# Attention operands: latent heads rebuilt from parts stored once, one transfer for the rows of the maxima, chosen blocks loaded from SBUF

## The diff under test

Three things. In the latent stage (`mla_stage`) the three parts of queries and keys are stored to two DRAM tensors, heads 0 to 7 at the start of a batch (six DMAs of 256 KB) and heads 8 to 15 during head 0 (six more); heads 1 to 15 then load an operand with three DMAs a side (48, 32 and 16 partitions) in place of six, the query's with one part repeated by a broadcast, and the slots of queries and keys are exchanged. Head 0 is still loaded with six DMAs a side from SBUF. Heads 2 and 3 are loaded after the first two transfers of maxima, no longer ahead of them. In both stages the rows of the maxima go in one DMA, where the latent stage had two and the sparse stage four. In the sparse stage (`nsa_stage`) the DRAM tensor of the chosen blocks is gone: each head reads its 64 rows from the SBUF tile `mst`, and at the start of a batch the key operands and the first part of the query operands of four heads are loaded before the wait for the chosen blocks. `sp_first` takes a range of heads and replaces `sp_start`; the other hunks adapt semaphore counts.

```diff
@@ -678,22 +679,25 @@
     def sp_rows(self, buf):
         sp = self.sp
         sp.wait_ge(self.s["mT_ready"], self.sc["mT_ready"].next())
-        for r in range(2 * self.nb):
-            sp.dma_start(self.QT[buf][self.RM + r:self.RM + r + 1, :], self.mT[r * NT:(r + 1) * NT, :])\
-                .then_inc(self.s["rows_loaded"], 16)
-
-    def sp_start(self):
-        for n in range(self.QBUF):
+        sp.dma_start(self.QT[buf][self.RM:self.RM + 2 * self.nb, :], self.mT[:, :]).then_inc(self.s["rows_loaded"], 16)
+
+    def sp_first(self, lo, hi):
+        for n in range(lo, hi):
             if n < self.kbuf:
                 self.sp_k(n, n)
             self.sp_q(n, n // self.group, n)
 
-    def sp_heads(self):
+    def sp_heads(self, between=None):
+
         self.sp_rows(3)
         self.sp_rows(0)
+        if between:
+            between(-1)
         for h in range(self.NH):
             if h < self.NH - 1:
                 self.sp_rows((h + 1) % self.QBUF)
+            if between:
+                between(h)
             self.sc["P_ready"].n += self.LU
             if h < self.NH - self.QBUF:
                 self.sp.wait_ge(self.s["P_ready"], self.sc["P_ready"].base + self.sc["P_ready"].n)
...
@@ -835,18 +839,18 @@
                      self.mb[:, :, :, :].rearrange("p a b c -> p (a b c)"), self.ident[:, :]).then_inc(self.s["S_ready"], 1)
 
     def pe_max_head(self, g, first=False, wait=True):
-        self.pe_loaded(g)
+        self.pe_loaded(g, first)
         for n in range(self.NV):
             if n == self.MSLOT:
                 self.pe_max_turn(wait)
             self.pe_max_bank(g, n, n + (n >= self.MSLOT), first)
 
-    def pe_loaded(self, g):
+    def pe_loaded(self, g, first=False):
         q, k = f"q_loaded{g % self.QBUF}", f"k_loaded{g // self.group % self.kbuf}"
-        self.pe.wait_ge(self.s[q], self.pc[q].next(self.q_inc))
+        self.pe.wait_ge(self.s[q], self.pc[q].next(self.q_first if first else self.q_inc))
         self.pe.sem_inc(self.s["apart"], 1)
         if g % self.group == 0:
-            self.pe.wait_ge(self.s[k], self.pc[k].next(self.k_inc))
+            self.pe.wait_ge(self.s[k], self.pc[k].next(self.k_first if first else self.k_inc))
             self.pe.sem_inc(self.s["apart"], 1)
 
     def pe_probs(self, g, u, at):
...
@@ -2029,12 +2033,10 @@
         HEADS_END = A.LU * NH + 2
 
         def q_parts(h, k, dst):
-            return [(dst[0:6 * DH, :], QR[bass.ds(h, 1), :, :].rearrange("o r t -> (o r) t")),
-                    (dst[6 * DH:6 * DH + NB, :], MR[bass.ds(k, 1), :, :].rearrange("o r t -> (o r) t"))]
+            return [(dst[0:6 * DH, :], QR[h, :, :]), (dst[6 * DH:6 * DH + NB, :], mst[k % 2 * NB:(k % 2 + 1) * NB, k // 2, :])]
 
         def k_parts(k, buf):
-            src = KR[bass.ds(k, 1), :, :].rearrange("o r t -> (o r) t")
-            return [(A.KT[buf][0:6 * DH, :], src), (A.KW[buf][0:6 * DH, WIN:], src)]
+            return [(A.KT[buf][0:6 * DH, :], KR[k, :, :]), (A.KW[buf][0:6 * DH, WIN:], KR[k, :, :])]
 
         def cur(eng, *which):
             return [Cursor(eng, s[n]) for n in which]
...
@@ -2078,16 +2080,17 @@
                         for slot in slots:
                             sp.dma_start(KR[:, slot * DH:(slot + 1) * DH, :], KpT[a][:, :])\
                               .then_inc(s["parts_stored"], 16)
-                    for half in range(2):
-                        sp.wait_ge(s["pt_copied"], ptc.base + chosen_at((half + 1) * NT // 2 - 1) + 1)
-                        cols = slice(half * T // 2, (half + 1) * T // 2)
-                        sp.dma_start(MR.rearrange("(a e) r t -> (e r) a t", e=2)[:, :, cols], mst[:, :, cols])\
-                          .then_inc(s["mst_stored"], 16)
-                    ptc.next(5 * NT)
                     sp.wait_ge(s["parts_stored"], pst.next(18 * 16))
-                    sp.wait_ge(s["mst_stored"], mss.next(32))
                     sp.sem_inc(apart, 1)
-                    A.sp_start()
+                    for k in range(A.kbuf):
+                        A.sp_k(k, k)
+                    first = [q_parts(h, 0, A.QT[h]) for h in range(A.QBUF)]
+                    for h in range(A.QBUF):
+                        sp.dma_start(*first[h][0]).then_inc(A.s[f"q_loaded{h}"], 16)
+                    sp.wait_ge(s["pt_copied"], ptc.next(5 * NT))
+                    sp.sem_inc(apart, 1)
+                    for h in range(A.QBUF):
+                        sp.dma_start(*first[h][1]).then_inc(A.s[f"q_loaded{h}"], 16)
                     A.sp_heads()
                     sp.wait_ge(s["res"], res.next())
                     sp.sem_inc(apart, 1)
...
@@ -2709,31 +2713,36 @@
         mask = sb("mask", [P, 256], BF16)
         PS = ctx.enter_context(nc.psum_tensor("a_PS", [P, 8 * 512], F32))[:, :]
         A = Attention(nc, ctx, "a_", 96, 96, HD, NH, 1, 4, False,
-                      dict(ident=ident, identf=identf, mask=mask, PS=PS, kv=NH), 6, 6)
+                      dict(ident=ident, identf=identf, mask=mask, PS=PS, kv=NH), (6, 3), (6, 3))
         bank = A.bank
         rd = sb("rd", [P, 2, 4, NH, 1])
         parts = [(QpT, 0), (KpT, 0), (QpT, 1), (KpT, 1)]
         rest = [OT[:, 0, :], OT[:, 1, :], xnT[:, 0, :], xnT[:, 1, :]]
         names = ("const cdma root normed transposed xT_copied OT_ready OT_copied lat_ready lat_copied tok_ready kv_taken q_taken "
-                 "out_ready out_taken q_roped k_roped rT_ready cast rested prep0 prep1 mixed h_ready r_ready stored_h stored_r "
+                 "out_ready out_taken q_roped k_roped rT_ready cast rested prep0 prep1 parts0 parts1 mixed h_ready r_ready stored_h stored_r "
                  "zeroed x_loaded0 x_loaded1 x_loaded2 x_loaded3").split()
         s = stage_semaphores(nc, ctx, "a_", names)
         apart = A.s["apart"]
         x_v = x_in.rearrange("(b c p) d -> b p c d", p=P, c=NT)
         h_v = h_out.rearrange("(b c p) d -> b p c d", p=P, c=NT)
         r_v = r_out.rearrange("(b c p) d -> b p c d", p=P, c=NT)
-        SLOTS = {0: (0, 3, 5), 1: (1, 4), 2: (2,)}, {0: (0, 1, 2), 1: (3, 4), 2: (5,)}
+        SLOTS = {0: (0, 1, 2), 1: (3, 4), 2: (5,)}, {0: (0, 3, 5), 1: (1, 4), 2: (2,)}
         HEADS_END = A.LU * NH + 2
 
-        def head_rows(tiles, side, h, dst):
-            return [(dst[slot * HD:(slot + 1) * HD, :], tiles[a][h % 8 * HD:(h % 8 + 1) * HD, h // 8, :])
-                    for a, slots in SLOTS[side].items() for slot in slots]
+        def direct(tiles, side, dst):
+            return [(dst[slot * HD:(slot + 1) * HD, :], tiles[a][0:HD, 0, :]) for a, slots in SLOTS[side].items() for slot in slots]
 
         def q_parts(h, k, dst):
-            return head_rows(QpT, 0, h, dst)
+
+            if h == 0:
+                return direct(QpT, 0, dst)
+            return [(dst[lo * HD:(lo + n) * HD, :], QR[a, h:h + 1, :, :].broadcast_to([n, HD, T])) for a, lo, n in ((0, 0, 3), (1, 3, 2), (2, 5, 1))]
 
         def k_parts(k, buf):
-            return head_rows(KpT, 1, k, A.KT[buf])
+
+            if k == 0:
+                return direct(KpT, 1, A.KT[buf])
+            return [(A.KT[buf][lo * HD:(lo + n) * HD, :], KR[0:n, k, :, :]) for lo, n in ((0, 3), (3, 2), (5, 1))]
 
         def tok_bank(j, n):
             return bank(3 * (j % 2) + n)
...
@@ -2764,16 +2773,35 @@
                     sp.dma_start(dst, src).then_inc(s["cdma"], 16)
                 for b in range(1, BATCH):
                     sp.dma_start(X[:, b, :, :], x_v[b]).then_inc(s[f"x_loaded{b}"], 16)
-                hr, rr, p0, p1 = cur(sp, "h_ready", "r_ready", "prep0", "prep1")
+                hr, rr, p0, p1, ps0, ps1 = cur(sp, "h_ready", "r_ready", "prep0", "prep1", "parts0", "parts1")
+
+                def store(k):
+                    for tiles, rows in ((KpT, KR), (QpT, QR)):
+                        for a in range(3):
+                            sp.dma_start(rows[a, 8 * k:8 * k + 8, :, :], tiles[a][:, k, :]).then_inc(s[f"parts{k}"], 16)
+
                 A.sp_cursors(sp, q_parts, k_parts)
+
+                def late(h):
+                    if h == -1:
+                        A.sp_first(2, A.QBUF)
+                    if h == 0:
+                        sp.wait_ge(s["prep1"], p1.next(2))
+                        sp.sem_inc(apart, 1)
+                        store(1)
+                    if h + A.QBUF == NH // 2:
+                        sp.wait_ge(s["parts1"], ps1.next(96))
+                        sp.sem_inc(apart, 1)
 
                 def body(b, more):
                     sp.wait_ge(s["prep0"], p0.next(2))
                     sp.sem_inc(apart, 1)
-                    A.sp_start()
-                    sp.wait_ge(s["prep1"], p1.next(2))
+                    A.sp_first(0, 1)
+                    store(0)
+                    sp.wait_ge(s["parts0"], ps0.next(96))
                     sp.sem_inc(apart, 1)
-                    A.sp_heads()
+                    A.sp_first(1, 2)
+                    A.sp_heads(late)
```

(34 more changed lines are left out.)

## The computation

```
# sparse attention, cut: three softmaxes a head, mixed by gates
imp = softmax(concat([-1000, mean of csim over the group's heads]))[..., 1:]
sel_vals, sel_idx = jax.lax.top_k(imp, NSEL)          # chosen blocks of 16 tokens
f_out = softmax(where(fmask, rq . fk * SCALE, NEG)) . fv
s_out = softmax(where(smask, qw . kcat * SCALE, NEG)) . vcat
out = gates[0] * c_out + gates[1] * f_out + gates[2] * s_out

# latent attention
k = concatenate([kv_d @ k_u_w, rope(x @ rope_k_w)], -1)   # (b, s, 16, 16)
q = concatenate([q_d @ q_u_w, rope(q_d @ rope_q_w)], -1)
scores = where(causal, einsum('bqhd,bkhd->bhqk', q, k) / sqrt(16), min)
out = einsum('bhqk,bkhd->bqhd', softmax(scores), v) @ o_w
```

## Where the time went without the edit

| | us |
|---|---|
| median of three runs | 6621.42 |
| the profiled execution, its own time | 6620.82 |
| span of its profile | 6619.0 |
| PE busy / DVE busy / ACT busy in the span | 5077.6 / 4393.1 / 2738.8 |
| latent attention, window 5600 to 5710 us (110 us inside one batch's heads): PE busy / DVE busy | 93.69 / 74.60 |
| issue to landing, median: a_QT<-a_QpT 32 KB / n_QT<-n_q_parts 96 KB / n_QT<-n_chosen 128 KB / n_chosen<-n_mst 512 KB / h_rows<-a_H 1024 KB | 2.0 / 2.1 / 2.5 / 3.0 / 4.5 |
| one issue by SyncE, median: a_QT<-a_QpT / n_q_parts<-n_QpT (256 KB, 128 partitions) / n_QT<-n_q_parts | 0.59 / 0.66 / 0.32 |

### Profiler output for the unedited kernel

How to read it: one execution, slowest core, us unless ns; L and a number is a source line. 1 busy time by engine, 2 the same in 40 slices (tenths; PEclk the granted TensorE clock), 3 DMA queues, 4 the chain that set the end, 5 groups by cost and what they waited for, 6 DMA issues and landing times. The chain is left out here.

```text
span 6619.0 us, 144303 instructions
## 1 busy us (share of the span) xinstructions
PE 5077.6 (77%) x47932; PEld 3280.1 (50%) x47932; DVE 4393.1 (66%) x8853; ACT 2738.8 (41%) x4047; POOL 1125.5 (17%) x2975
## 2 busy tenths in 40 slices
PE   3886688568758869957986895798689566776799
PEld 2554355345535545535654564465456434444455
DVE  3886688478838864547766775776677465565455
ACT  2553455245434431214652562465256443443421
POOL 2000000010001100021430341144034211211100
PEclk8787787778778879978997997899799788988899
DMA  2442344144314421010001101100111111111300
GB/s 61 97 99 66 76 96 99 36 102 97 90 52 97 97 65 54 13 48 26 26 18 47 34 26 35 35 27 19 47 32 29 41 39 34 36 37 38 99 7 20
DMA packets 223231, 346.71 MB, mean 52 GB/s; under 512 B 72437, under 2 KB 142085, under 8 KB 221461
## 3 DMA queue, kind: packets, MB, share of 16 engines
q1 hardware_dynamic: 222740, 340.05, 19.9%
HBM read 120.83 MB, written 58.26 MB: 27 GB/s over the span
## 5 line engine op out<-in xcount | busy, mean ns | idle before, releaser
L959 ACT ACTIVATE n_PT<-n_PS 128x1024 f32<-128x1024 f32 (+1 forms) x768 | 777.2, 1015 | 336.5 <-PE n_PS L861 165.6
L1017 DVE TENSOR_REDUCE n_mp<-n_PS 128x1 f32<-128x512 f32 (+3 forms) x1536 | 738.5, 549 | 127.3 <-PE n_PS L813 92.1
L724 POOL TENSOR_SCALAR_AFFINE_SELECT n_PT<-n_PT 128x256 f32<-128x256 f32 (+2 forms) x2048 | 655.9, 349 | 864.7 <-ACT n_PT L959 822.0
L1466 PE MATMUL s_PS<-s_RX,s_RB 64*128 64x192 f32 x4096 | 562.2, 431 | 151.1 <-DVE s_E L1765 68.6
L1466 PEld LDWEIGHTS s_PS<-s_RX,s_RB 64*128 64x128 f32 x4096 | 464.1, 252 | 285.0 <-issue 192.4
L1017 DVE TENSOR_REDUCE a_mp<-a_PS 128x1 f32<-128x512 f32 (+3 forms) x768 | 382.0, 551 | 200.4 <-PE a_PS L813 181.8
L813 PE MATMUL n_PS<-n_KT,n_QT 112*128 112x512 bf16 (+3 forms) x1536 | 425.8, 341 | 63.4 <-DMA n_QT<-n_chosen 35.0
L252 PE MATMUL m_ps<-m_xT,m_W 128*128 128x512 f32 x1024 | 464.5, 597 | 2.5 <-DVE m_Wd L431 2.5
L1765 DVE TENSOR_TENSOR s_E<-s_E,s_PS 128x512 f32<-128x512 f32 x512 | 333.7, 681 | 181.2 <-ACT s_Btok L1641 181.2
L1630 ACT ACTIVATE s_E<-s_PS 128x512 f32<-128x512 f32 x512 | 278.0, 594 | 415.3 <-PE s_PS L1455 414.6
L879 PE MATMUL n_PS<-n_PT,n_Vst 128*9 128x128 f32 x12288 | 412.6, 275 | 33.2 <-POOL n_PT L724 21.4
(11 more groups left out here) (478 smaller groups left out, 10304.5 us busy)
## 6 DMA issues: line engine op xcount, KB each, us to landing
s_CS<-s_kk SPq DMA_DIRECT2D x512, 128.0 KB, 2.3
s_CS<-s_ang SPq DMA_DIRECT2D x512, 128.0 KB, 2.4
s_tauB<-s_tau_rows SPq DMA_DIRECT2D x272, 128.0 KB, 2.5
n_QT<-n_chosen SPq DMA_DIRECT2D x128, 128.0 KB, 2.5
n_q_parts<-n_QpT SPq DMA_DIRECT2D x48, 256.0 KB
n_QT<-n_q_parts SPq DMA_DIRECT2D x128, 96.0 KB, 2.1
a_KT<-a_KpT SPq DMA_DIRECT2D x384, 32.0 KB, 2.0
a_QT<-a_QpT SPq DMA_DIRECT2D x384, 32.0 KB, 2.0
```

The costliest lines, as they stand in the source:

```text
L724: return self.pool.affine_select(out=x, in_=x, compare_op=ALU.is_ge, fill=0.0, base=base, pattern=[[0, n] for n in shape[:-1]] + [[sign, s ...
L959: act.activation(self.PT[g % 2][:, u, 0:n], self.ubuf(at)[:, 0:n], ACT.Exp).then_inc(self.s["P_taken"], 1)
L1017: ins = dve.tensor_reduce(self.mp[:, k0 // 4, 0, i:i + 1], bank[:, col:col + kn * P], AX, ALU.max)
L1466: mm = pe.matmul(GB[1 - k % 2][:, hh, c, :], RB[q][r, t:t + P], RX[q][r, 2 * k + c, :], start=True, stop=True)
```

## Measured

The kernel now needs 0.95% less time.

The kernel takes 6557.01 us after the change (6547.02 to 6566.19), beside 6621.80 us for the kernel before in the same comparison: 64.8 us less, a ratio of 0.9905 with a 95% interval of 0.9885 to 0.9924. The forecast was 6535 us. The profiled execution took 6566.19 us, 9 us above the median.

A forecast was written before the change was run, and what follows sets the result against it. The prediction took the order of SyncE's DMA issues to set the pace in the latent attention. It summed 28 (batch starts) + 42 (heads) + 16 (sparse attention) = 86 us saved, giving 6535 us, range 6495 to 6570.

The forecast's parts named there:

- the queue of issues paces the heads: Latent attention, inside heads: TensorE waits 56.3 us for maxima queued behind twelve loads; shortening the queue was to save 42 us.
- the loads fall from twelve to six: Latent attention, per head: SyncE's queue has 7 issues in place of 14, so most of the 56.3 us goes.
- the scores of a batch start 7 us earlier: Latent attention, batch start: maxima no longer wait behind 48 loads, scores start about 7 us earlier, 28 us in four batches.
- Head 1 came about when forecast: Latent attention, batch start: head 1 was to follow near 5564, about 2 us later than before.
- the stores landed 2.4 us after their last issue, not 4.5: Latent attention, batch start: six stores, about 4 us of issue, landed near 5558 to 5559, from 4.5 us for 1 MB.
- the stretch from head 1 to head 2: Latent attention, batch start: head 1 near 5564, maxima right behind it, head 2's operands near 5572.
- the chosen blocks come 4 us a batch earlier: Sparse attention, batch start: chosen rows read from SBUF are issued at about 3063, not 3067.11; 4 us a batch, 16 in all.
- one transfer of the maxima in place of four takes nothing off the sparse stage: Sparse attention: one transfer of maxima for four takes nothing off the path, since TensorE hardly waits there.
- The rival: Latent attention: stores and read back delay head 1 some 20 us a batch, lower clock in heads; 6640 us, slower 0.02.

## Review

### Why the prediction was right about the sign and the size, and where its steps missed

The cause of the outcome is this. In the heads of the latent attention SyncE, which issues every DMA, needed 8.9 us of issuing for each head (twelve operand loads from SBUF and two transfers of the maxima, about 0.63 us each), 9.2 us with its gaps, where a head takes 8.2 to 8.3 us once the queue is shorter, with TensorE busy for 93 to 95% of the time; the rows of the maxima that TensorE waits for stood at the end of that queue. The change brought the queue down to 4.3 us, a head to 8.3 us and the stage from 991.8 to 931.6 us. It was shown by the issue count alone: with the operands loaded as before and only the maxima in one transfer the stage took 938.4 us; with one of those loads cut in two, same bytes, 988.8 us; with three cut in two, 1060.5 us.

- That the queue of issues paces the heads: right. The forecast took 42 us for it out of 56.3 us of waits, on the ground that VectorE's maxima would absorb some. The term was too small. The stage fell by 60.2 us, of which the start of the batches gave only about 3. VectorE absorbed nothing that shows: TensorE's waits for its reductions of the maxima were 29.5 us before and 27.0 us after. And the products ran faster besides: the same 7604 TensorE instructions of the stage took 676.8 instead of 691.1 us, with a granted clock of 1.00 instead of 0.97 in the heads (100 us of each batch's heads, all four batches).
- That the loads fall from twelve to six, and that this is what helps: only half right. The queue has to fall below the 8.2 us that TensorE takes for a head, and how is nearly the same. The single transfer of the maxima alone took 53.4 us, the new loads alone 44.6 us, both 60.2. Twelve loads from DRAM with the single transfer gave 926.2 us. The forecast counted 7 issues for 14 and did not see that one fewer than 14 brings most of it.
- That the scores of a batch start 7 us earlier, 28 us in all: this step failed. In the second batch they started 0.9 us earlier (35.9 instead of 36.8 us after its first load), and by the first exponential of each batch the four sum to some 3 us. VectorE's wait of 45.3 us for the transfers of the maxima did go, and with it 43.6 us that TensorE waited behind it, but TensorE got 49.1 us of new waits for the operands of heads 1 and 2. Head 1 came about when forecast: its first product started 22.5 us after the batch's first load, where the forecast had 21.7. Two misses cancel in that: the stores landed 2.4 us after their last issue, not 4.5, and head 1's operands were ready 9.1 us after their first issue, for which the forecast left 5 to 6. What failed is the stretch from head 1 to head 2, given 8 us (5564 to 5572 in the forecast) and measured at 13.4 us. Head 2's operands are issued after the maxima of head 0; those come out of VectorE 3.7 us after head 1's first product, the first load is issued 1.0 us later, and from there to the first product with head 2's operands it is 8.7 us. With head 2's operands issued ahead of the maxima of head 0 the scores started 28.6 to 28.9 us after a batch's first load, where they had started 35.5 to 36.0 us after it with the change and 36.1 to 36.9 us before, and the stage took 907.0 us, 24.6 us less: that is nearly the missing term.
- Why the loads from DRAM take that long: they are issued as three a side, and products followed the last issue by 5.0 to 5.2 us. With the same rows in six loads of 16 partitions from the same DRAM tensors it was 1.8 us; counted from the first issue, heads 1 and 2 were ready 1.7 and 0.5 us sooner, and the first exponential of a batch came 2.2 to 3.3 us earlier. Of the three loads two have 3 and 2 as their slowest dimension (the repeats of the query's part, the parts of the key), the third and all of the six have 16 rows. After the last issue for head 1 the busy share of the 16 DMA engines was 0.19, 0.14 and 0.13 in three stretches of 1 us, the work of 3.0, 2.2 and 2.1 engines. The Trainium skill, page "DMA: Bandwidth & Descriptors", section "Rules for kernel authors", states that the number of DMA engines of a transfer is set by the slowest dimension that is not 1, so that a leading broadcast of c copies confines it to at most c engines. By that rule the two larger loads run on at most 3 and 2 engines, and the shares agree with it. A run that changes this dimension alone, with the number of loads kept, was not made.
- That the chosen blocks come 4 us a batch earlier straight from SBUF: close. From the last copy of them to the first product it was 7.4 to 9.4 us in the four batches before and 3.0 to 4.1 us after, 4.6 us a batch less on average, 18.6 us in all. The stage fell by 16.9 us, where 16 were forecast.
- That one transfer of the maxima in place of four takes nothing off the sparse stage: nearly. TensorE's waits for them there, 5.4 us before, are gone after the change and came back with 4.4 us when the four transfers were put back. The stage took 4.4 us longer then, little more than the 3.3 us between runs with the same code.
- The rival, that the stores and the read back keep head 1 waiting for 20 us a batch: the wait exists, 5.1 us a batch, and the granted clock in the heads did not fall; it rose from 0.97 to 1.00.

In sum, 86 us were forecast and the two stages gave 77.1: the start 25 too many, the heads 15 too few. That the sum came near owes something to luck, since the two large misses have opposite signs. The total gave 64.8. In the two profiled executions the total fell by 54.6 us, and there nearly all of the difference to 77.1 is the first stage, whose code is the same: 21.9 us longer after the change. That stage took 2480.3 us in the profile of before and 2477.3 to 2509.2 us in the seven others. How much of the 12 us between the two stages and the median total it explains was not measured. Whether it is slower on average after the change is open; the runs that would tell were not made.

The Trainium skill says on the same page, section "Issuing engines are not separate DMA queues", that issuing from several engines only saves the sequencer's time to start a DMA, "which is usually small relative to the DMA itself". In this case it is not small: a load of 16 partitions from SBUF took 0.59 us to issue and 2.0 us from issue to landing, and 14 issues of 0.63 us a head were the pace of the stage.

### What to carry to other kernels

Add up the issue time of the queue per iteration and set it beside the period of the busiest engine: as long as it is longer, every issue counts in full. Here one issue of 0.65 us in each of 64 heads is 42 us, and the stage lost 50, as TensorE's products ran slower too. Once the queue is shorter, further savings inside the iterations bring next to nothing (6.1 us of issues a head gave a stage of 926.2 us, 4.3 us gave 931.6), but an issue on the path of a batch's start still costs: with the rows of the maxima in two transfers again, 5.1 us of issues a head, the stage took 947.2 us, and eight of TensorE's nine waits for them fell in the first 58 us of a batch. The small waits of TensorE on a tiny transfer were here the sign of a full queue, not of a slow transfer. When loads are merged to save issues, check when they land and what they stand behind: the order of the loads at the start of four batches was worth 25 us, and three merged loads a side were ready 0.5 to 1.7 us later than six small ones, counted from the first issue, although they were all issued sooner.

### What the runs showed of the hardware that was not expected

- An issue on SyncE takes less time for a source in DRAM: a transfer of 16 partitions of 2 KB had a median of 0.42 us from DRAM and 0.59 us from SBUF. Three merged loads from DRAM took 0.61 us each, so half the loads saved only a third of the issue time (3.65 instead of 5.4 us a head).
- A transfer of 8 partitions costs as much to issue as one of 16: seven loads, two of them of 8, took 4.47 us to issue, six of 16 took 3.75.
- The same 192 KB of a head landed 1.8 us after the last of twelve issues, and 5.0 to 5.2 us after the last of six. In the latter case the DMA engines did the work of 3.0, then of 2.2 and 2.1 engines out of 16.
